# A vision tower on one core: the fourteen middle groups written out with constants instead of an engine loop

## The chip, the core and the metric

The kernel runs on one core of a Trainium2 chip. A core has five engines, each with its own instruction stream: TensorE (PE in the profile, with its weight loads as PEld), VectorE (DVE), ScalarE (ACT), GpSimd (POOL) and SyncE (SP), which here only starts transfers. The engines meet through semaphores: an instruction may wait until a counter has reached a value, and may raise a counter when it is done. The metric is the device time of the whole program in microseconds; less is better. The median of three runs before the change is 1822.97 us (1819.29 to 1828.12).

## What is computed

64 images of 224x224 are cut into 14x14 = 196 patches of 768 numbers each, 12,544 tokens in all. Cut to what matters:

```python
h = patches @ W.T + b                       # 768 -> 192 per token
n = layernorm(h)
q, k, v = n @ wq.T + bq, n @ wk.T + bk, n @ wv.T + bv   # 12 heads of 16
q, k = p_rope(q), p_rope(k)
h = h + softmax(q @ k.T) @ v @ wo.T + bo    # 196 x 196 for each image and head
m = layernorm(h)
e = argmax(m @ Wg + bg)                     # one of 4 experts per token
h = h + gelu(m @ W1[e] + b1[e]) @ W2[e] + b2[e]         # 192 -> 768 -> 192
```

## The kernel before

The program has two phases. Phase 1 does everything up to the choice of the expert. It works on groups of four images (784 tokens, seven tiles of 112 tokens), 16 groups in all, numbered 0 to 15 here. Phase 2 gathers the tokens of each expert in 101 tiles of 128 and runs the feed-forward part; it has engine loops of its own, over four tiles each, which the change leaves alone.

In phase 1 a group is a `Body`. It has four steps (`i`), one for each image, and each step has twelve slots, one for each head. In a slot TensorE makes the scores of a later head (`s_bank`, line 691), from which VectorE takes the row maximum (`nmax`, L1043), and the transposed scores of this head (`st_bank`, L709), whose exponential ScalarE takes (`prob`, L899); every fourth slot the probabilities are multiplied with v (`o_bank`, L721). Between these stand the jobs of `jobs_of`, an order written out by hand: the patch product, layer norm, q, k and v of the next group, and the output product, the residual and the choice of expert for the group before. So each of the 14 middle groups (1 to 14) runs the same jobs in the same slots. POOL computes the rotation of q and k and the last terms of their split into three bf16 parts; SP writes these parts to memory and reads them back stacked for the score products (lines 490 and 495), and loads the patches.

What an instruction waits for is a number worked out from the group: `wait(eng, sem, value)` at line 209 takes an int or an expression of registers. Five kinds of body exist: prologue, first (group 0), mid, last (group 15) and tail. `all_bodies` gives them to PE, ACT, DVE and POOL in this order. There the middle groups are an engine loop, seven passes over two groups each, because two buffers alternate:

```python
    with eng.Fori(0, (NG - 2) // 2) as pair:
        run(Body("mid", pair * 2 + 1, 1, pair, pair))
        run(Body("mid", pair * 2 + 2, 0, pair + 1, pair))
```

The loop's own instructions carry line 248: a count and a compare-and-branch at its end. Inside it the group number is a register, so the values that are waited for are computed by register instructions ahead of the waiting ones. SP has its own loop (line 552) of six passes, with the last two middle groups already written out after it, since the loads stop there.

Of the kernel before, what the change touches and what calls it, by code (L numbers as in the profile page):

```python
# [52 lines left out]
NG = B // GI  # L53
# [190 lines left out]
def all_bodies(eng, run):  # L244

    run(Body("prologue", 0, 0))
    run(Body("first", 0, 0))
    with eng.Fori(0, (NG - 2) // 2) as pair:
        run(Body("mid", pair * 2 + 1, 1, pair, pair))
        run(Body("mid", pair * 2 + 2, 0, pair + 1, pair))  # L250
    run(Body("last", NG - 1, 1))
    run(Body("tail", NG, 0))


def build(nc, xT, wtok, wqk, wv, wo, w1, b1, w2, btok, bqk, bv, bo, wg, bg, b2, rope_cos, rope_sin,
# [6 lines left out]
    with ExitStack() as whole:  # L262
# [47 lines left out]
        with ExitStack() as ctx:  # L310
# [120 lines left out]
            def _(sp):  # L431
# [67 lines left out]
                def run(bd):  # L499
                    g = bd.g  # L500
                    if bd.kind == "prologue":
                        for t in range(NT):
                            if t == 5:
                                stack(0, 0)
                            load_next(bd, 0, t)
                        for m in range(1, GI - 1):
                            stack(0, m)
                        return
                    if bd.kind == "tail":
                        store_rows(NG - 1, (NG - 1) % 2)  # L510
                        return
                    for i in range(GI):
                        if i == 0:
                            stack(g, GI - 1)
                        if bd.kind == "first":
                            prepare_phase2(i)
                        if i == 2 and bd.kind != "first":
                            store_rows(g - 1, 1 - bd.parity)

                        for t in A_TILES[i]:  # L520
                            if bd.kind == "last":
                                break
                            if isinstance(g, int) and g + 2 >= NG:
                                break
                            load_next(bd, i, t)
                        if i > 0 and bd.kind != "last":
                            stack(g + 1, i - 1)
# [21 lines left out]

                run(Body("prologue", 0, 0))  # L550
                run(Body("first", 0, 0))
                with sp.Fori(0, (NG - 2) // 2 - 1) as pair:
                    run(Body("mid", pair * 2 + 1, 1, pair, pair))
                    run(Body("mid", pair * 2 + 2, 0, pair + 1, pair))
                run(Body("mid", NG - 3, 1))
# [9 lines left out]
            def _(pe):  # L565
# [234 lines left out]

                pe.wait_ge(wtok_loaded, 32)
                all_bodies(pe, run)

            @block.scalar
            def _(act):
# [66 lines left out]
                def run(bd):  # L872
# [11 lines left out]
                    for i in range(GI):  # L884
                        image = bd.g * GI + i
                        start_up = bd.kind == "first" and i == 0
                        for slot in range(NH):
# [14 lines left out]
                            do_jobs(bd, i, slot, image)  # L902

                all_bodies(act, run)

            @block.vector
            def _(dve):
# [274 lines left out]
                def tile_table():  # L1182
# [29 lines left out]
                    dve.tensor_copy(tile_place[:, :], te[:, 2, :]).then_inc(table_made, 1)  # L1212

                all_bodies(dve, run)
                tile_table()

# [445 lines left out]
```

How the kernel before makes its waits and increments, by code:

```python
def wait(eng, sem, value):  # L209
    if not (isinstance(value, int) and value <= 0):
        eng.wait_ge(sem, value)
# [245 lines left out]
                def prepare_phase2(e):  # L458
                    low, high = w1[:, :, 0, :], w1[:, :, 1, :]
                    sp.dma_start(w1a_sb[0:KC, e, :], low[:, e, :]).then_inc(w1_loaded, 16)
                    sp.dma_start(w1a_sb[KC:128, e, :], high[0:128 - KC, e, :]).then_inc(w1_loaded, 16)
                    for f in range(2):
                        sp.dma_start(w1b_sb[64 * f:64 * f + 64, e, :],
                                     high[128 - KC:KC, e, f * HID // 2:(f + 1) * HID // 2]).then_inc(w1_loaded, 16)
                    row = (b1[0], low[0], low[64], high[128 - KC])[e]
                    sp.dma_start(shift_rows[NE * e:NE * e + NE], row).then_inc(w1_loaded, 16)
                    if e == 0:
                        sp.wait_ge(pool_set, 5)
                    for f in range(FILLS // NE * e, FILLS // NE * (e + 1)):
                        sp.dma_start(list_d.rearrange("(f p n) o -> f p (n o)", f=FILLS, p=128)[f],
                                     sentinels[:]).then_inc(filled if f else rows_stored[0], 16)
                    if e < NE - 1:
                        return
                    sp.wait_ge(filled, 16 * (FILLS - 1))
                    sp.dma_start(rows_d[NTOK:NTOK + 1, :], zero_row[:]).then_inc(rows_stored[1], 16)
# [430 lines left out]
                def chain(ins, s, value):  # L908
                    ins.then_inc(s, 1)
                    dve.wait_ge(s, value)
```

## Time and profile before

| | before |
|---|---|
| median of 3 runs | 1822.97 us |
| the profiled execution's own time | 1826.15 us |
| its span, from first to last instruction | 1824.3 us |
| instructions in the span | 50690 |
| PE matmul, busy | 1676.2 us (92%), 14254 matmuls |
| PE weight loads | 1389.1 us (76%) |
| DVE | 1166.8 us (64%) |
| ACT | 826.1 us (45%) |
| POOL | 978.1 us (54%) |
| mean granted TensorE clock | 0.964 of full speed |

How to read it: busy times of different engines overlap, since they work side by side. PE's busy time counts a matmul from its start to a modelled end, and matmuls overlap each other, so what counts on PE are stretches in which nothing starts. Phase 1 with its middle groups takes about the first 1250 us of the span, the last group and the start of phase 2 the time to 1400 us, and the expert tiles the rest. Granted clock 1.00 is 2.4 GHz, 0.50 is 1.2 GHz. A wait is named by the engine and line that ended it; "issue" is time in which the engine waited for nothing that the profile shows.

### The profile page before, as it was taken

What the parts mean: (1) busy time and instruction counts of PE and PEld (TensorE: products, weight loads), DVE (VectorE), ACT (ScalarE), POOL (GpSimd) and SP (SyncE); (2) the same over time, 40 slices, a digit from 0 to 9 for tenths busy, and PEclk for the clock granted to TensorE, in tenths of its full rate; (3) what the DMA queues carried; (4) which work ended last, traced back from release to release, by engine and by line L of the source; (5) the groups of instructions that cost most, each with busy time, mean ns of one, the idle gap of its engine ahead of it and who ended that gap; (6) DMA issues with size and microseconds to landing.
All of it is one profiled execution on the core that took longest, in us unless ns stands there. A gap on an engine that the chain in (4) does not pass through costs nothing. (4 is left out here: it accounts for less than half of the span.)

```text
span 1824.3 us, 50690 instructions
## 1 busy us (share of the span) xinstructions
PE 1676.2 (92%) x14254; PEld 1389.1 (76%) x14255; DVE 1166.8 (64%) x3765; ACT 826.1 (45%) x1916; POOL 978.1 (54%) x1537
## 2 busy tenths in 40 slices
PE   5699998999999999999999989998939999999999
PEld 4577777777777777778777777776529999999998
DVE  3466876878677677867868767776544444444443
ACT  1365655555455555555556555554312222222222
POOL 4254656556464555646556565562235555555554
PEclk9899999999999999999999999998659999999999
DMA  4454534435344444444434444434011111111111
GB/s 132 107 144 105 142 103 114 124 91 136 94 106 110 102 129 102 125 101 113 127 92 128 102 114 115 94 85 128 1 34 40 44 46 41 43 40 45 42 43 39
DMA packets 170136, 165.23 MB, mean 91 GB/s; under 512 B 122230, under 2 KB 139090, under 8 KB 169802
## 3 DMA queue, kind: packets, MB, share of 16 engines
q1 hardware_dynamic: 153514, 142.33, 31.0%
q0 software_dynamic: 13344, 19.74, 3.8%
q8 instruction: 105, 1.72, 0.4%
q10 hardware_dynamic: 3072, 0.61, 0.2%
q14 instruction: 101, 0.83, 0.2%
HBM read 113.43 MB, written 48.82 MB: 89 GB/s over the span
## 5 line engine op out<-in xcount | busy, mean ns | idle before, releaser
L1043 DVE TENSOR_REDUCE nmax<-s_bank 98x2 f32<-98x392 f32 x768 | 425.5, 562 | 233.6 <-PE s_bank L691 218.2
L899 ACT ACTIVATE prob<-st_bank 98x392 f32<-98x392 f32 x768 | 380.7, 496 | 412.9 <-PE st_bank L709 378.4
L691 PE MATMUL s_bank<-kst,qst 96*98 96x196 bf16 x1536 | 270.0, 259 | 44.1 <-DVE nmax L1043 24.6
L691 PEld LDWEIGHTS s_bank<-kst,qst 96*98 96x98 bf16 x1536 | 164.1, 126 | 144.7 <-DVE nmax L1043 73.1
L709 PE MATMUL st_bank<-qst,kst 98*98 98x196 bf16 x1536 | 257.6, 255 | 7.4 <-DMA qst<-nT 5.7
L1534 ACT ACTIVATE hT<-h_bank 128x768 f32<-128x768 f32 x101 | 81.8, 810 | 338.7 <-PE h_bank L1492 335.5
L1500 PE MATMUL y_bank<-x_sb,hT 128*128 x1212 | 214.1, 327 | 0.9 <-DVE y L1573 0.9
L1262 POOL TENSOR_TENSOR qkT<-qkT,part 96x448 f32<-96x448 f32 x105 | 108.3, 1032 | 194.3 <-ACT part L807 194.3
L1551 DVE TENSOR_SCALAR xn<-got 128x192 f32<-128x192 f32 x202 | 73.2, 403 | 192.8 <-DMA got<-token_rows,row_idx 192.6
L1500 PEld LDWEIGHTS y_bank<-x_sb,hT 128*128 128x128 f32 x1212 | 194.6, 191 | 1.6 <-issue 1.5
L709 PEld LDWEIGHTS st_bank<-qst,kst 98*98 98x98 bf16 x1536 | 157.7, 127 | 37.8 <-issue 24.1
L977 DVE CUSTOM_DVE_ANT_0 junk<-h,wg_sb 112x192 bf16<-112x192 f32 x448 | 181.7, 442 | 0.2
L721 PE MATMUL o_bank<-prob,v_sb 98*17 98x196 f32 x3072 | 174.7, 342 | 0.6 <-ACT prob L899 0.6
L612 PE MATMUL work<-wqk_sb,hnT 96*112 96x384 f32 x448 | 168.9, 500 | 5.6 <-ACT hnT L807 5.6
L1431 POOL DMA_INDIRECT got<-token_rows,row_idx x101 | 115.4, 1142 | 96.4 <-DVE hb L1556 74.9
L1447 POOL DMA_INDIRECT out_dram<-y,out_idx x101 | 105.5, 1044 | 110.1 <-POOL out_idx L1442 82.2
L1487 PE MATMUL h_bank<-xnT,w1a_now 128*128 128x128 f32 x1212 | 153.2, 277 | 1.2 <-ACT xnT L1526 1.2
L1487 PEld LDWEIGHTS h_bank<-xnT,w1a_now 128*128 128x128 f32 x1212 | 149.5, 193 | 2.1 <-ACT xnT L1526 2.0
L581 PE MATMUL work<-wtok_sb,x_sb 128*112 128x192 f32 x672 | 136.6, 341 | 8.8 <-DMA btok_sb<-btok_dram 8.8
L1284 POOL DMA_INDIRECT expert_lists<-tok_now,place_i x112 | 110.9, 991 | 40.9 <-issue 32.7
L587 PE MATMUL work<-wtok_sb,x_sb 128*112 128x192 f32 x672 | 129.2, 329 | 0.0
L1269 POOL TENSOR_TENSOR part<-qkT,part 96x448 bf16<-96x448 f32 x105 | 108.7, 1035 | 28.6 <-ACT part L807 28.2
(133 smaller groups left out, 2923.1 us busy)
## 6 DMA issues: line engine op xcount, KB each, us to landing
x_sb<-xT_dram SPq DMA_DIRECT2D x112, 336.0 KB, 3.4
parts<-part SPq DMA_DIRECT2D x384, 73.5 KB, 2.8
qst<-parts SPq DMA_DIRECT2D x384, 73.5 KB, 2.3
kst<-parts SPq DMA_DIRECT2D x384, 73.5 KB, 2.3
token_rows<-h SPq DMA_DIRECT2D x16, 594.1 KB, 4.7
x_sb<-w_dram SPq DMA_DIRECT2D x1, 2304.0 KB, 10.8
qst<-nT ACTq DMA_DIRECT2D x128, 4.6 KB
expert_lists<-tok_now,place_i POOLq DMA_INDIRECT x112
```

The source lines that it names most:

```text
L581: pe.matmul(bank[0:TP, 0:E], x_sb[:, t, j, :], wtok_sb[:, j, :], start=(j == 0), stop=False)
L587: mm = pe.matmul(bank[0:TP, 0:E], x_sb[:, t, j, :], wtok_sb[:, j, :], start=(j == 0), stop=(j == PJ - 1))
L612: mm = pe.matmul(bank[0:TP, 0:2 * E], hnT[0:KC + c, c, t * TP:(t + 1) * TP], wqk_sb[0:KC + c, c, :], start=(c == 0), stop=(c == 1))
L691: mm = pe.matmul(s_bank[hd % S_BANKS][0:QC, k * TOK:(k + 1) * TOK], qst[0:SK, f, s, k * QC:(k + 1) * QC], kst[0:SK, f, s, :], start=True, ...
L709: mm = pe.matmul(st_bank[hd % 2][0:QC, k * TOK:(k + 1) * TOK], kst[:, i, s, k * QC:(k + 1) * QC], qst[:, i, s, :], start=True, stop=True)
L721: mm = pe.matmul(o_bank[32 * q:32 * q + HD + 1, 0:TOK], v_sb[:, par, 2 * i + k, hd, :], prob[:, prob_of(i, hd), k, :], start=(k == 0), sto ...
L899: act.activation(prob[:, prob_of(i, slot), :, :], st_bank[slot % 2][0:QC, 0:2 * TOK].rearrange("p (k t) -> p k t", k=2), ACT.Exp, scale=fl ...
L977: ins = dve.tensor_tensor_reduce(junk[:, e, :], h2[:, par, t, 0:E], wg_sb[:, e, :], 1.0, 0.0, ALU.mult, ALU.add, logit[:, e, t:t + 1])
L1043: dve.tensor_reduce(nmax[:, :, stack_of(hd)], s_bank[hd % S_BANKS][0:QC, 0:2 * TOK].rearrange("p (k t) -> p k t", k=2), AX.X, ALU.max, neg ...
L1431: pool.indirect_dma_start(out=got[:, par, :], out_offset=None, in_=rows_d, in_offset=bass.IndirectOffsetOnAxis(ap=row_idx[:, par:par + 1]. ...
L1487: pe.matmul(h_bank[par][:, f, k * FT:(k + 1) * FT], w1a_now[:, par, j * 128:(j + 1) * 128], xnT[:, par, 0, :], start=(k == 0), stop=False)
L1500: mm = pe.matmul(y_bank[:, 0:E], hT[:, par, j, :], w2_sb[:, bass.ds(e, 1), j, :].rearrange("p e n -> p (e n)"), start=(j == 0), stop=(j == ...
```

## The change

Both engine loops over the middle groups become loops of the program that writes the kernel: the bodies of groups 1 to 14 stand one behind the other in each engine's instruction stream, with the group number a constant.

```diff
@@ all_bodies (PE, ACT, DVE, POOL)
     run(Body("first", 0, 0))
-    with eng.Fori(0, (NG - 2) // 2) as pair:
+    for pair in range((NG - 2) // 2):
         run(Body("mid", pair * 2 + 1, 1, pair, pair))
         run(Body("mid", pair * 2 + 2, 0, pair + 1, pair))
@@ block.sync (SP)
                 run(Body("first", 0, 0))
-                with sp.Fori(0, (NG - 2) // 2 - 1) as pair:
+                for pair in range((NG - 2) // 2 - 1):
                     run(Body("mid", pair * 2 + 1, 1, pair, pair))
                     run(Body("mid", pair * 2 + 2, 0, pair + 1, pair))
```

On PE, this is the end of the loop's second group before, where a pass ends and the next one begins at the loop's first instruction. `work` is a PSUM bank for the small products (here v), REGISTER_ALU computes a value that is waited for, and the two rows of L248 are the loop's:

```order
L709 MATMUL st_bank<-qst,kst 98x196 x2
L633 MATMUL work<-wv_sb,hnT 98x192 x4
L212 REGISTER_ALU
L691 MATMUL s_bank<-kst,qst 98x196 x2
L248 REGISTER_ALU
L248 COMPARE_AND_BRANCH
```

And the same place now, where group 2 ends and group 3 begins:

```order
L709 MATMUL st_bank<-qst,kst 98x196 x2
L633 MATMUL work<-wv_sb,hnT 98x192 x4
L691 MATMUL s_bank<-kst,qst 98x196 x4
L709 MATMUL st_bank<-qst,kst 98x196 x2
L581 MATMUL work<-wtok_sb,x_sb 112x192 x3
```

No matmul has moved against another. The branch and the register instruction are gone, and the score product that began a pass (the second two of the four L691) stands right behind the one that ended it.

On DVE the end of a pass before; `h` is the residual of the group before, L962 its moments, L1043 the row maxima:

```order
L1039 REGISTER_ALU
L1043 TENSOR_REDUCE nmax<-s_bank 98x2
L915 REGISTER_ALU
L957 TENSOR_TENSOR h<-work,h 112x2x192
L962 BN_STATS stats<-h 112x6 x2
L1039 REGISTER_ALU
L1043 TENSOR_REDUCE nmax<-s_bank 98x2
L248 REGISTER_ALU
L248 COMPARE_AND_BRANCH
```

And now:

```order
L1043 TENSOR_REDUCE nmax<-s_bank 98x2 x2
L957 TENSOR_TENSOR h<-work,h 112x2x192
L962 BN_STATS stats<-h 112x6 x2
L1043 TENSOR_REDUCE nmax<-s_bank 98x2 x2
L969 BN_AGGR h<-stats 112x2 x2
```

Again the work stands in the same order, without register instructions and without the branch.

## Rows read from the trace of the kernel before

**Rows 1.** By middle group: length; PE, PEld, DVE, ACT, POOL busy; clock; DMA share; GB/s.

```profile
238.70:316.70 78.00, 72.61 (x652) 57.72 (x650) 58.30 (x195) 44.61 (x109) 45.82 (x72) 1.00 0.44 112
316.70:392.40 75.70, 72.56 (x652) 57.86 (x651) 57.20 (x192) 43.11 (x106) 43.66 (x70) 1.00 0.43 110
392.40:471.20 78.80, 72.72 (x654) 57.81 (x651) 58.36 (x195) 44.56 (x109) 45.60 (x72) 1.00 0.46 112
471.20:551.60 80.40, 77.26 (x652) 61.08 (x651) 57.29 (x192) 43.23 (x106) 43.61 (x70) 0.94 0.43 104
551.60:630.30 78.70, 72.97 (x654) 57.86 (x651) 58.37 (x195) 44.43 (x109) 45.92 (x72) 1.00 0.45 111
...
706.00:784.00 78.00, 72.69 (x653) 57.76 (x651) 58.30 (x195) 44.62 (x109) 45.87 (x72) 1.00 0.46 116
...
859.70:937.90 78.20, 72.59 (x652) 57.73 (x650) 58.35 (x195) 44.50 (x109) 45.67 (x72) 1.00 0.45 113
...
1013.60:1092.60 79.00, 72.73 (x654) 57.83 (x651) 58.40 (x195) 44.68 (x109) 45.66 (x72) 1.00 0.46 114
1092.60:1169.80 77.20, 74.06 (x652) 58.65 (x651) 57.21 (x192) 43.12 (x106) 43.61 (x70) 0.98 0.43 107
1169.80:1245.50 75.70, 72.45 (x653) 57.81 (x651) 57.74 (x194) 43.71 (x108) 44.85 (x71) 1.00 0.36 83
```

**Rows 2.** The loop's own instructions by engine queue, line 248: min/median/max ns.

```profile
L248 PEldq COMPARE_BRANCH  x7: 76/4359/5249, 311.8 to 1243.0; - x7
...
L248 DVEq COMPARE_BRANCH  x7: 55/63/72, 314.5 to 1245.6; - x7
...
L248 POOLq COMPARE_BRANCH  x7: 40/53/53, 315.3 to 1246.4; - x7
```

**Rows 3.** PE's timeline where a pass ends: start, length, idle before in brackets.

```profile
314.04 0.33 PE L691 MATMUL s_bank<-kst,qst 96*98 96x196 bf16 x2
316.50 0.36 PE L691 MATMUL s_bank<-kst,qst 96*98 96x196 bf16 x2 [2.13 <-issue]
```

**Rows 4.** PE's timeline where group 1 becomes group 2, inside a pass.

```profile
238.32 0.50 PE L691 MATMUL s_bank<-kst,qst 96*98 96x196 bf16 x4
```

**Rows 5.** Idle time of PE before line 691 by cause: us, times.

```profile
  issue: 14.7, 6
```

**Rows 6.** DVE's timeline where the pass ends.

```profile
317.94 0.57 DVE L1043 TENSOR_REDUCE nmax<-s_bank 98x2 f32<-98x392 f32 x1 [2.96 <-issue]
```

**Rows 7.** The stretches of middle groups with a lower clock, columns as in rows 1.

```profile
472.20:475.60 3.40, 3.40 (x27) 2.12 (x26) 1.20 (x7) 0.83 (x2) 0.96 (x2) 0.50 0.44 109
...
509.70:516.50 6.80, 6.80 (x40) 5.48 (x41) 3.72 (x14) 1.64 (x4) 2.14 (x4) 0.50 0.55 150
...
1093.40:1096.80 3.40, 3.40 (x26) 2.11 (x25) 1.50 (x8) 0.76 (x3) 0.96 (x2) 0.50 0.41 95
```

**Rows 8.** Instruction queues in group 1, 163.1 to 238.7 us: packets, MB, share.

```profile
q8 instruction: 5, 0.08, 0.5%
q14 instruction: 6, 0.05, 0.3%
```

**Rows 9.** PE's waits in group 3, 316.7 to 392.4: us, times, longest.

```profile
PE s_bank L691 <- DVE nmax L1043: 1.3, 4, 0.3
PE work L677 <- DVE seen L1000: 0.9, 1, 0.9
PE work L623 <- POOL qk L1255: 0.4, 2, 0.2
```

**Rows 10.** PE's waits in group 0, 86.5 to 163.1, which is written with constants.

```profile
PE s_bank L691 <- DVE nmax L1043: 1.2, 4, 0.3
PE work L623 <- POOL qk L1255: 0.5, 1, 0.5
```

**Rows 11.** SP's waits in groups 1 and 2, 163.1 to 314.

```profile
SPq L438 <- DVE h L920: 10.1, 5, 2.9
SPq L307 <- POOL part L1269: 4.2, 4, 1.6
```

## The prediction, before the change was run

> **What bounds the kernel now.** I first cut the span into middle groups, from the first transposed-score matmul of one group to that of the next, and read the busy times of each [rows 1]. All engines do the same amount of work in each group: 652 matmuls, give or take two, and some 57 to 58 us of DVE. PE is the fullest, 72.6 of 75.7 us in group 3, against 57 on DVE, 43 on ACT and 44 on POOL. So a middle group costs what PE costs, 75.7 us, and what is to be seen is how far each group's length lies above this. Groups 3 and 14 are at 75.7 (so are 7, 9 and 11, which are not shown, and group 1 has 75.6). The even groups 2, 4, 6, 8, 10 and 12 are longer, at the same clock of 1.00 and with the same PE busy time. These are the groups at whose end the loop jumps back. Group 14 ends the loop without a jump and is not longer. Groups 5 and 13 are longer too, but with more PE busy time and a clock of 0.94 and 0.98.
>
> Then I looked at the place itself. Where a pass ends PE starts two score matmuls at 314.04 and the next two at 316.50, with 2.13 us of idle time put down to "issue": no semaphore was late [rows 3]. At the same place inside a pass, from group 1 to group 2, the same four matmuls stand as one block of 0.50 us [rows 4]. The view of line 691 counts six such idle times, 14.7 us together [rows 5]. The loop's own instructions say where they come from: PE's compare-and-branch took 4359 ns in the median and up to 5249, and 76 ns where the loop ends without a jump [rows 2]. PE's sequencer comes to the branch about 2.2 us before the matmuls already queued have started (311.8 in rows 2 against 314.04 in rows 3), so of the 4.36 us only the rest is seen. On DVE the branch itself shows 63 ns, but the next instruction has 2.96 us of "issue" before it [rows 6].
>
> **The change, part by part.**
>
> 1. Six taken branches go. The price is read from the group lengths [rows 1], each less the 75.7 us of a group without a jump: 2.3 (group 2), 3.1 (4), 3.0 (6), 2.3 (8), 2.5 (10), 3.3 (12), 16.5 us together. The idle time alone gives 14.7 [rows 5]; it is less because it counts from a modelled matmul end, while normally the next matmul starts before that end. I take 16.5. Nothing hides it: PE is the bounding engine, it stands still, and no later group makes up for it, since group 3, right behind a stall, needs 75.7 us like group 14, which has none before it. What is late next when PE does not stall? DVE stalls at its own branch for 2.96 us [rows 6], and that branch goes as well. The crossing without a branch, group 1 to 2, shows what then happens: PE goes straight on [rows 4].
>
> 2. The clock. It fell to half in three stretches of the middle groups [rows 7]. Two of them, at 472.2 and 1093.4, begin within 1.5 us of the end of a stall, and those are the two longest stalls, behind groups 4 and 12. Group 13 has nothing else wrong with it and is 77.2 - 75.7 = 1.5 us too long. Group 5 is 4.7 us too long and has both the stretch at 472.2 (3.4 us long) and one at 509.7 (6.8 us); by the 1.5 of group 13 the second one cost about 3.2. Without the stalls I expect the two short dips to go, 3.0 us. The one at 509.7 has no stall before it, so it may stay, go or come elsewhere: between 0 and 3.2 us, and I take half, 1.6. The Trainium skill (TensorE: Matmul & The Clock Gate, section "HAM oscillation — how this bites in real kernels") says that gaps in which PE idles make the clock gate throttle PE again, so that the next work starts cold. By that rule all dips behind stalls go; the trace agrees for two of the six stalls.
>
> 3. The register instructions go on every engine, on PE and DVE about one before each second or third piece of work. If they held PE up, a group with constants would wait less. Group 0 is such a group, and its PE waits 1.2 us, in four pieces, for the row maxima [rows 10]; group 3 with registers waits 1.3 us, in four pieces [rows 9]. So I take 0. The bounds: the three waits of PE shown for group 3 add up to 2.6 us [rows 9], and if constants took 1 us off each of 14 groups it would be 14 us; on the other side nothing that constants add is seen, 0. The 0.9 us wait for the choice of expert is a chain of vector operations, not of register ones, so most of the 2.6 cannot go.
>
> 4. SP loses its loop too. Its loop already ended after group 12: groups 13 and 14 are written with constants on SP, and group 14 has 75.7 us like group 3. So 0. Cover: in groups 1 and 2, with no jump in between, SP waited 10.1 us for DVE's patch sums to be ready and 4.2 us for POOL [rows 11], 14.3 us together or some 7 us of slack per group, so it stays ahead of PE also when PE no longer stalls. If it did not, PE would wait for the stacked parts.
>
> 5. What the change adds is code: each engine now reads 14 bodies once instead of two bodies seven times. In group 1 the two instruction queues moved 5 and 6 packets, 0.08 and 0.05 MB [rows 8], so the code is streamed in already while a pass runs, and the group without a jump still takes its 75.6 us. PE's stream therefore brings no new transfers. POOL may be another case: its branch took 53 ns [rows 2] and no "issue" time follows it, so its loop body seems to have been kept, and now it must be streamed as well. I cost that at 0: POOL is idle for 32 of 76 us of a group [rows 1], and in group 0, whose code is read once on every engine, PE waits for POOL's rotation 0.5 us [rows 10], against 0.4 in group 3 [rows 9]. If each new block of POOL's code came as late as DVE's after a branch, 2.96 us, see the rivals.
>
> The Trainium skill (Runtime: NRT & Kernel Launch, section "Instruction fetch mechanics") says that instructions are fetched ahead in sequence, that this is mostly hidden, and that a taken branch to a page outside the small window held forces a fetch before execution can go on. The trace shows both: the stall at each jump [rows 2, 3] and none in group 3. The page's "mostly" is the part that speaks against this change: its cost, if there is one, is already in the 75.7 us.
>
> **The sum.** The profiled execution took 1826.15 us (span 1824.3 and 1.85 around it). 1826.15 - 16.5 - 3.0 - 1.6 = 1805.0. The median of the runs shown is 3.2 us below the profiled one, about what one such dip costs; from the median it is 1822.97 - 16.5 - 3.0 = 1803.5. I say 1804.
>
> **Rivals.**
>
> - The stalls go, but the clock dips as often as before, only elsewhere. For it: the dip at 509.7 had no stall before it, and clock dips also stand at the start and around 1300 us. Against it: twelve of the fourteen middle groups show none. Time: 1826.15 - 16.5 = 1809.7, or 1806.5 from the median.
> - The register instructions did cost PE, somewhere that groups 0 and 3 do not show alike, because group 0 has other jobs. At 0.5 to 1 us of the 2.6 us of waits per group, 7 to 14 us more: 1790 to 1797.
> - No gain: PE runs straight into something that the stall covered, for instance SP's transfers, and waits there instead. For it: DVE and SP have some lag at any time. Against it: the crossings inside a pass. Time: 1823.
> - Slower: the instruction supply. With no body kept anywhere, one block of code per group arrives late on an engine that PE needs, at the 2.96 us that DVE lost after a branch [rows 6]: 14 x 2.96 = 41 us, so 1804 + 41 = 1845. It decides from 16.5 / 14 = 1.2 us per group on. For it: POOL and SP have never run middle groups without their loops, and more code is fetched over the whole program. Against it: PE, DVE and ACT stream within a pass already, and the odd groups show no loss.
>
> **Chances.** My forecast 0.66, the dips stay 0.16, the register instructions 0.10, no gain 0.04, slower 0.04. The range that should hold 8 in 10: from 1797 (the near end of the register rival) to 1812 (dips as before, and a little more). This measurement can tell about 0.5% from no change, 9 us, so faster means below 1814. Faster 0.92, within 0.5% 0.04, slower 0.04.
>
> **What would show it.** In the changed profile: all middle groups 75.7 us long, the even ones too, except where the clock falls; no "issue" idle time of some 2 us before line 691; no line 248; PE's waits for the row maxima in a middle group still about 1.3 us. A middle group clearly under 75.5 us would prove me wrong on the register instructions, an "issue" gap within a group or a long idle time on POOL with no releaser on the instruction supply, and low-clock stretches as many as before on the clock. The stretch after 1245 us should be as long as before, within the few us that the clock there may move.

## The result and the profile after

The changed kernel takes 1815.81 us in the median of 12 runs (1806.05 to 1821.9), the kernel before 1823.35 us in 12 runs beside it (1817.41 to 1835.15). The ratio is 0.9947, with a 95% interval from 0.9925 to 0.997. So it is faster, by 5.5 to 14 us; that is clear of no change, but well under 2%. I had said 1804 with a range of 1797 to 1812, a gain of 19 us: the direction was right, the size was not, and the measured time lies outside the range.

Two later comparisons of the same two kernels, on two other chips, gave ratios of 0.9919 (0.9893 to 0.9945) and 0.9923 (0.9896 to 0.9949), so about 14 us. Below it matters that the times of one and the same kernel spread over 15 us and more.

| | before | after |
|---|---|---|
| the profiled execution's own time | 1826.15 us | 1812.56 us |
| its span | 1824.3 us | 1810.7 us |
| instructions in the span | 50690 | 45441 |
| PE matmul, busy | 1676.2 us | 1680.7 us |
| DVE, ACT, POOL busy | 1166.8, 826.1, 978.1 us | 1160.2, 825.6, 973.1 us |
| packets of the two instruction queues | 105 and 101 | 90 and 77 |
| mean granted TensorE clock | 0.964 | 0.958 |

The same work is done with 5249 fewer instructions and less code fetched, not more, and at a lower mean clock. These are the middle groups of the changed kernel, in the columns of [rows 1]:

```profile
243.10:318.60 75.50, 72.39 (x654) 57.76 (x652) 57.69 (x194) 43.89 (x108) 43.99 (x71) 1.00 0.44 113
318.60:394.10 75.50, 72.36 (x653) 57.74 (x652) 57.57 (x195) 43.85 (x108) 44.02 (x71) 1.00 0.45 112
394.10:472.80 78.70, 75.55 (x653) 60.16 (x651) 57.46 (x195) 43.94 (x108) 44.24 (x71) 0.96 0.44 108
472.80:551.40 78.60, 75.50 (x653) 60.04 (x650) 57.50 (x194) 43.78 (x108) 44.19 (x71) 0.96 0.45 110
551.40:628.60 77.20, 73.97 (x653) 58.60 (x652) 57.49 (x194) 43.80 (x108) 44.56 (x71) 0.98 0.46 113
...
854.90:933.60 78.70, 75.58 (x653) 60.18 (x652) 57.46 (x194) 43.92 (x108) 44.26 (x71) 0.96 0.43 109
933.60:1010.60 77.00, 73.90 (x653) 58.56 (x651) 57.62 (x194) 43.89 (x108) 43.98 (x71) 0.98 0.43 110
```

Groups 2 and 3 are 75.5 us long, and so are the seven that are not shown, within 0.4 us. Group 2, which was 78.0 us in [rows 1], has lost its stall. Groups 4, 5, 6, 10 and 11 are longer by 3.2, 3.1, 1.7, 3.2 and 1.5 us, and each of them has a clock below 1.00. No other cause of length is seen in the middle groups.

PE's timeline where group 2 becomes group 3, the place that [rows 3] show of before:

```profile
318.24 0.50 PE L691 MATMUL s_bank<-kst,qst 96*98 96x196 bf16 x4
318.58 0.33 PE L709 MATMUL st_bank<-qst,kst 98*98 98x196 bf16 x2
```

It reads like [rows 4]: four score matmuls in one block and no idle time. In PE's idle time before line 691 the cause "issue" is gone, and the largest left is

```profile
  DVE nmax L1043: 20.5, 56
```

The five stretches of lower clock in groups 1 to 14, the counterpart of [rows 7]:

```profile
432.20:439.00 6.80, 6.80 (x43) 5.47 (x42) 3.19 (x14) 2.72 (x7) 1.85 (x4) 0.50 0.53 147
510.70:517.50 6.80, 6.80 (x42) 5.37 (x41) 3.18 (x13) 2.42 (x6) 1.99 (x4) 0.50 0.60 165
589.20:592.60 3.40, 3.40 (x27) 2.13 (x26) 2.12 (x11) 0.83 (x2) 1.13 (x3) 0.50 0.44 114
893.00:899.80 6.80, 6.80 (x42) 5.48 (x41) 3.15 (x13) 2.62 (x6) 1.89 (x4) 0.50 0.56 152
971.50:974.90 3.40, 3.40 (x27) 2.13 (x27) 2.20 (x11) 0.84 (x2) 1.02 (x3) 0.50 0.43 114
```

Take each start from its group's start: 432.2 - 394.1 = 38.1, 510.7 - 472.8 = 37.9, then 37.8, 38.1 and 37.9 us. All five begin at one place of the group. The one of before at 509.7, which I had left open, lies 38.5 us into group 5. PE's timeline ahead of the first of them in the changed kernel:

```profile
429.27 0.37 PE L691 MATMUL s_bank<-kst,qst 96*98 96x196 bf16 x2 [0.39 <-ACT prob L899]
429.47 0.33 PE L709 MATMUL st_bank<-qst,kst 98*98 98x196 bf16 x2
430.71 0.33 PE L677 MATMUL work<-seen,tri 112*112 112x4 f32 x2 [0.90 <-DVE seen L1000]
430.89 0.34 PE L678 MATMUL work<-seen,ones 112*112 112x4 f32 x2
```

And ahead of the one at 509.7 in the kernel before:

```profile
508.11 0.37 PE L691 MATMUL s_bank<-kst,qst 96*98 96x196 bf16 x2 [0.32 <-DVE nmax L1043]
508.32 0.34 PE L709 MATMUL st_bank<-qst,kst 98*98 98x196 bf16 x2
509.59 0.41 PE L677 MATMUL work<-seen,tri 112*112 112x4 f32 x2 [0.94 <-DVE seen L1000]
```

This is the wait for the choice of expert (`seen`, line 675 on PE), which every middle group has in both kernels: 14 times, 13.2 us together before and 11.9 us now ([rows 9] have one of them). In the changed kernel, after two idle times of 0.39 and 0.90 us with four small matmuls between, the clock falls 1.5 us after the second one ended; but only in five of fourteen groups that look alike.

Where the 13.6 us between the two profiled executions come from, by the lengths of the stretches: the start up to group 0 took 2.1 us less (86.5 and 84.4), group 0 took 6.7 us more (76.6 and 83.3; its code is the same), groups 1 to 14 took 13.5 us less (1082.4 and 1068.9), and the rest 4.7 us less (580.6 and 575.9). The start and the rest are counted with the 1.85 us outside the span. Only groups 1 to 14 are the change's own stretch. Group 0 contains the same 2 us wait for stacked parts in both, and after it the clock was low for 3.4 us in one profile and 13.7 us in the other.

### The profile page after: what moved, and what is told of

Same layout as the page of the kernel before. It is cut to its first block and busy times, and to the rows that moved or that the text cites. A ratio compares the mean times of both kernels' runs of the same rounds, so it can differ in the third digit from the quotient of the medians.

```text
span 1810.7 us, 45441 instructions
## 1 busy us (share of the span) xinstructions
PE 1680.7 (93%) x14254; PEld 1393.3 (77%) x14255; DVE 1160.2 (64%) x3765; ACT 825.6 (46%) x1916; POOL 973.1 (54%) x1537
## 5 line engine op out<-in xcount | busy, mean ns | idle before, releaser
L1043 DVE TENSOR_REDUCE nmax<-s_bank 98x2 f32<-98x392 f32 x768 | 421.0, 556 | 219.2 <-PE s_bank L691 206.8
L691 PE MATMUL s_bank<-kst,qst 96*98 96x196 bf16 x1536 | 269.8, 260 | 31.4 <-DVE nmax L1043 20.5
L691 PEld LDWEIGHTS s_bank<-kst,qst 96*98 96x98 bf16 x1536 | 164.7, 127 | 132.9 <-DVE nmax L1043 84.3
```

The lines of the kernel that those rows point to most:

```text
L691: mm = pe.matmul(s_bank[hd % S_BANKS][0:QC, k * TOK:(k + 1) * TOK], qst[0:SK, f, s, k * QC:(k + 1) * QC], kst[0:SK, f, s, :], start=True, ...
L1043: dve.tensor_reduce(nmax[:, :, stack_of(hd)], s_bank[hd % S_BANKS][0:QC, 0:2 * TOK].rearrange("p (k t) -> p k t", k=2), AX.X, ALU.max, neg ...
```

## The experiments

All ratios are to the kernel before, run on the same chip. The chips differ: the median of the kernel before is 1827.7 us on the one of the repeated kernel, the filled kernels and the two passes, 1832.6 us on that of the moved choice of expert and of the two half changes, 1833.51 us on that of the matmuls behind the wait. So times of two chips are compared by these ratios. A dip is a stretch at half clock, and "low" is the summed time at half clock within groups 1 to 14.

**The changed kernel again**

> The changed kernel once more, for a second profile and more times. Theory A (the branch stalls are gone in full, 16.5 us, and the registers give some 3 more, but TensorE's clock falls more often at the wait for the choice of expert, 38 us into a middle group): groups without a low clock take 75.45 us, each group with a dip 1.5 to 3.2 us more, every dip inside groups 1 to 14 starts about 38 us into its group; number and place of the dips differ from the first profile. Theory B (the gain is smaller for another reason, and the clock is chance alone): some groups without a dip are longer than 75.5 us. Median near 1815 in both.

Measured: 1814.22 us (12 runs), ratio 0.9919 (0.9893 to 0.9945). Groups 1 to 14 took 1068.9 us, to the tenth what the first profile had, but with the dips in other groups: 6, 7, 11, 13 and 14, all 37.8 to 38.2 us into the group. The nine other middle groups took 75.1 to 75.5 us. Theory A holds as far as it goes; that the idle time at this place is the cause is not shown by this.

**PE kept busy at the wait, without and with the loop**

```diff
                     bank, written = begin(bd, i, "route", 0)
+                    for n in range(5):
+                        pe.matmul(bank[0:TP, 256:256 + TP], tri[:, :], ones[:, :], start=True, stop=True)
                     pe.wait_ge(seen_made, group + 1)
```

> The changed kernel, in which PE does five matmuls without use into a free part of its bank just before it waits for the choice of expert, where it stood still for 1.1 us in each group. It adds about 0.96 us of PE work inside that wait, so the groups stay 75.45 us. Theory A: no low clock in groups 1 to 14, all 14 groups 75.4 to 75.6 us, time some 6 to 12 us below the changed kernel, 1804 to 1810. Theory B: the time is that of the changed kernel, 1815, or a little above.

> The same useless matmuls in the kernel with the loop. Theory A: no dips at the wait for the choice of expert; dips behind the longest branch stalls may stay (1.5 us each). The difference to the filled kernel without the loop is then the stalls and registers alone, with what clock they cost: 17 to 24 us, so about 1827 against 1806, or less where the loop kernel also gains by the filling. Theory B: the difference stays at about 8 us.

Measured: without the loop 1799.87 us (6 runs), ratio 0.9841 (0.98 to 0.9881). I had expected 1804 to 1810, so the gain is larger than theory A's: the kernel is 14 us faster than the changed kernel on the same chip, though it does 70 matmuls of no use more in groups 1 to 14 alone. Its groups 1 to 14 as one stretch, and group 4:

```profile
162.70:1218.70 1056.00, 1024.32 (x9243) 821.78 (x9241) 803.53 (x2703) 613.21 (x1499) 621.49 (x996) 1.00 0.44 112
...
389.00:464.40 75.40, 73.16 (x663) 58.71 (x661) 57.45 (x194) 43.79 (x108) 44.23 (x71) 1.00 0.44 112
```

The clock is 1.00 over the whole stretch, and 1056.0 is 14 x 75.43. PE has ten more matmul instructions in a group (663, since a matmul of this type shows as two) and 0.8 us more busy time, and the group is no longer for it. At the wait itself:

```profile
424.38 0.33 PE L711 MATMUL st_bank<-qst,kst 98*98 98x196 bf16 x2
424.55 1.16 PE L676 MATMUL work<-ones,tri 112*112 112x112 f32 x10
425.54 0.34 PE L679 MATMUL work<-seen,tri 112*112 112x4 f32 x2
```

From the scores to the first product of the choice (L679 here) it is 1.16 us, where the changed kernel had 1.24 with nothing in between. So 12.9 us of the changed kernel's groups 1 to 14 (1068.9 - 1056.0) were the clock's; its nine groups without a dip are as long as these, 75.41 us in the mean.

With the loop the same filling gives 1824.41 us (12 runs), ratio 0.9977 (0.9946 to 1.0007), not told apart from before. Its profile has no dip 38 us into a group either, but three of 6.8 us right behind branch stalls, 1.3 to 1.4 us into groups 3, 5 and 7. In the profiles groups 1 to 14 differ by 26.9 us (1082.9 and 1056.0), 9.8 of them for these three dips; the medians differ by 24.5 us, just over the 17 to 24 expected, and theory B's 8 us are out. So filling this wait pays only without the loop: with the loop the clock still falls behind the stalls.

**The same matmuls behind the wait**

```diff
                     bank, written = begin(bd, i, "route", 0)
                     pe.wait_ge(seen_made, group + 1)
+                    for n in range(5):
+                        pe.matmul(bank[0:TP, 256:256 + TP], tri[:, :], ones[:, :], start=True, stop=True)
```

> The changed kernel with the same five useless matmuls, but behind the wait for the choice of expert instead of ahead of it: as many matmuls as in the filled kernel, and the idle time stays. Theory A (it is the idle time at this wait that lets the clock fall): groups without a dip 0.96 us longer, 76.4, dips still there some 38 us into some groups, time 1815 + 13 = 1828. If it were the number of matmuls or the changed group length as such that kept the clock up: no dips, 1812.

Measured: 1827.85 us (12 runs), ratio 0.9958 (0.9927 to 0.9988). Groups without a dip took 76.1 to 76.7 us, and four had one. Groups 1 to 14 as one stretch, and the longest of the dips:

```profile
164.10:1247.50 1083.40, 1039.38 (x9243) 831.53 (x9242) 803.79 (x2703) 613.85 (x1499) 623.21 (x996) 0.99 0.44 109
...
354.30:364.50 10.20, 10.20 (x57) 8.72 (x56) 3.90 (x15) 2.30 (x5) 2.89 (x5) 0.50 0.44 120
```

It began 37.1 us into group 3. As many matmuls as in the filled kernel, the idle time left in place (0.91 us in group 3), and the dips are back. In the profiles 27.4 us lie between the two (1083.4 and 1056.0): the added matmuls explain 14, since a group without a dip grew by 1.0 us, and the dips 13. So in this kernel the dips 38 us into a group need the idle time at this wait, and not only a group of this length or with fewer matmuls. The time is less exact. Theory A had said 1828, and 1828 was measured, but by luck: the kernel before is 5.8 us slower on this chip than on that of the repeated kernel. By the ratios the kernel stands some 7 us above the changed one (0.9958 against 0.9919 and 0.9923), not 13, and 21 us above the filled one.

**The choice of expert one slot later**

```diff
-ROUTE = ((1, "hot", 10), (1, "seen", 11), (2, "route", 0), (2, "place", 1))
+ROUTE = ((1, "hot", 10), (1, "seen", 11), (2, "route", 1), (2, "place", 2))
```

> The changed kernel with the choice-of-expert product on PE one slot later (and VectorE's use of it one slot later), so that PE has other matmuls while VectorE finishes the chain; nothing is added. Theory A (this wait is what lets the clock fall, 38 us into a group): the wait of 1.1 us per group goes, 14 groups at about 74.4 us, and no dip 38 us into a group; 1815 - 15 - 10 = 1790. If only the wait counted and the clock did not: 1800.

> The same move in the kernel with the loop. Theory A: the difference to the same kernel without the loop shows what the loop costs where the wait for the choice of expert plays no part: 16.5 us of stalls, 3 to 4 us of registers, and 0 to 10 us of dips behind the stalls, so 1810 to 1820. Rival (the loop's stalls are worth only some 8 us): 1798.

Measured: without the loop 1820.19 us (12 runs), ratio 0.9948 (0.9925 to 0.997); with the loop 1851.29 us (6 runs), ratio 1.0113 (1.0076 to 1.015). Both expectations of the time failed: the groups became longer, not shorter. The small products take their three banks in the order of their jobs, so the move gives them other banks, and PE got a new wait, shown by the view of line 642 (the transpose of the attention output):

```profile
  DVE h L920: 16.1, 14
```

That is 1.15 us in each middle group, and the waits for the row maxima grew by another 0.9 us per group (25.8 us in the 14 groups against 13.3), so more was added than the 0.85 us that went, and the groups came to 76.7 us. What the pair shows all the same: in the kernel without the loop not one middle group has a dip (low: 0 us), and the times of 12 runs lie between 1818.5 and 1827.1. Idle times of up to 1.3 us at other places of the group did not bring the clock down here; the two of 0.39 and 0.90 us close together did in the changed kernel. And the loop costs 31 us here. In the profiles it is 27.9 us (1102.6 and 1074.7): 13.3 in the stalls, 5.8 in three dips, and 8.8, or 0.6 per group, in groups that have neither (77.1 to 77.6 us against 76.7). That last part is more than the 0.25 of the other kernels. That it is again the registers, which weigh more where DVE's answer is waited for, is likely but was not tested.

**Registers and branches apart: two passes of six groups**

```diff
+    with eng.Fori(0, 2) as twice:
+        for k in range(3):
+            run(Body("mid", twice * 6 + (k * 2 + 1), 1, twice * 3 + k, twice * 3 + k))
+            run(Body("mid", twice * 6 + (k * 2 + 2), 0, twice * 3 + (k + 1), twice * 3 + k))
+    run(Body("mid", NG - 3, 1))
+    run(Body("mid", NG - 2, 0))
```

> Groups 1 to 12 in an engine loop of two passes over six groups (one taken branch, registers in twelve groups), groups 13 and 14 with constants; SP all constants. Tells branches from registers. If the 0.25 us per group between 75.70 and 75.45 is the registers': groups without branch and dip take 75.7 up to group 12 and 75.45 for 13 and 14, one stall of 2.3 to 3.3 us at the end of group 6, in all 5 to 6 us above the changed kernel. If the registers cost nothing: 75.45 everywhere and 2.5 us above.

Measured: 1818.53 us (12 runs), ratio 0.995 (0.9917 to 0.9984), 4.3 us above the changed kernel on its chip, where 5 to 6 were expected; by the time alone this can't be told from the 2.5 us without a cost of registers, and the lengths decide. Groups 2, 6 and 13:

```profile
247.00:322.70 75.70, 72.42 (x653) 57.73 (x651) 57.65 (x194) 43.82 (x108) 44.91 (x71) 1.00 0.43 114
...
551.50:629.80 78.30, 72.62 (x652) 57.71 (x650) 58.36 (x195) 44.56 (x109) 45.66 (x72) 1.00 0.45 115
...
1096.80:1172.30 75.50, 72.43 (x653) 57.74 (x651) 57.70 (x194) 43.89 (x108) 44.46 (x71) 1.00 0.43 114
```

Within one kernel, the groups with registers and without a dip take 75.7 to 75.9 us, those with constants (13 and 14) 75.5, and the one taken branch, at the end of group 6, costs 2.6 us. So the registers cost about 0.2 us per group, and the branch costs what [rows 1] say.

**One engine or the others written out**

In the first the loop is kept on ACT, DVE and POOL, in the second on PE alone (an argument of `all_bodies` for each engine).

> Middle groups written out on PE (and SP), engine loop kept on ACT, DVE and POOL. If PE's own branch is what costs, the even groups lose their 2.3 to 3.3 us. If the branches of DVE and ACT, which stand still 3.0 and 2.0 to 2.5 us, come through as well, PE runs into a wait for the row maxima or the exponentials at the group's end: I expect most of it, about 2 us per pass, to stay, since PE has only two score banks to run ahead with. So even groups without a dip 77.3 to 78 us; 6 x 2 = 12 us above the changed kernel.

> The other way round: the engine loop kept on PE alone, written out on ACT, DVE, POOL and SP. PE's stall should stay in full, 2.1 to 3.2 us of issue idle time before line 691 six times, even groups 77.8 to 78.9 us, so 13 to 17 us above the changed kernel. If instead the stall came from all engines fetching code at once, it is shorter here, under 2 us. The registers on DVE and the others being gone, groups without a branch show whose registers cost the 0.25 us: 75.7 if PE's, 75.45 if the others'.

Measured: PE alone written out 1829.95 us (10 runs), ratio 0.9975 (0.9941 to 1.001). Here the stall moves across the group boundary: PE runs into the next group and stands there, waiting for a row maximum. DVE is late with it for no wait that the profile shows, ACT stands still for 3.9 us beside it, and in the 5 us around the place the queue q14 moved 4 packets of instructions, as many as in the whole of group 4. PE's timeline at the start of group 5, and DVE's at the same place:

```profile
477.18 0.37 PE L696 MATMUL s_bank<-kst,qst 96*98 96x196 bf16 x2 [2.75 <-DVE nmax L1048]
```

```profile
476.56 0.57 DVE L1048 TENSOR_REDUCE nmax<-s_bank 98x2 f32<-98x392 f32 x1 [4.00 <-issue]
```

Group 5 took 78.5 us at a clock of 1.00, group 9 77.2, and the groups without a stall or a dip 75.7 to 75.8. Summed over the six odd groups behind a jump, less their dips, some 11 us of stalls are left, about the 12 expected; but they stand in the odd groups, where I had looked for them in the even ones. In time the kernel stands some 10 us above the changed one by the ratios (0.9975 against 0.9919 and 0.9923).

All but PE written out 1828.29 us (10 runs), ratio 0.9984 (0.9952 to 1.0016). Its even groups took 77.2 to 78.4 us, 1.8 to 3.0 above the others, and the view of the score line has the idle time of [rows 5] again, one time fewer and shorter:

```profile
  issue: 10.7, 5
```

The stalls come to some 13 us here, less than the 16.5 of [rows 1], and most even groups are shorter than the 77.8 to 78.9 us expected. I had expected 13 to 17 us above the changed kernel; by the ratios (0.9984 against 0.9919 and 0.9923) it is 11 to 12. Its groups without a branch took 75.3 to 75.6 us although PE computes its values in registers, while in the other kernel, where PE has constants and the others registers, they took 75.7 to 75.8. The 0.25 us per group are thus not PE's but those of the engines that PE waits for. PE's waits for POOL's rotation in groups 1 to 14 show the largest part of it, before and in the changed kernel:

```profile
PE work L623 <- POOL qk L1255: 7.3, 35, 0.3
PE work L623 <- POOL qk L1255: 2.8, 15, 0.3
```

They are 2.8 us too with the loop on PE alone, and 8.1 us with PE alone written out.

So to get the gain, the loop has to go on all engines: the time of neither half can be told from that of the kernel before, since some 11 us of stalls are left with PE alone written out and some 13 with the others written out, of 14 to 16.5 with all the loops.

**How often the clock falls: more profiles**

> The kernel before once more, for a second profile of its clock. Its length without any dip is 1799.9 (filled kernel) + 16.5 (stalls) + 3.5 (registers) = 1820, so its median of 1823 to 1828 leaves 3 to 8 us for dips in groups 1 to 14, against some 13 in the changed kernel. I expect dips behind the longest stalls and now and then one 38 us into a group, together 3 to 8 us. Rival: the loop's profile on record was lucky and others lose as much as the changed kernel, 12 us.

> As the look before: a third profile of the loop kernel, 3 to 8 us of dips in the middle groups, or some 12 by the rival.

> As the two looks before: a fourth profile of the loop kernel, 3 to 8 us of dips in the middle groups, or some 12 by the rival.

> The changed kernel again, a third profile, beside two of the loop kernel on the same chip. Without low clock groups 1 to 14 take 1056 us here and 1075 to 1076 us in the loop kernel. Theory A (the clock falls at the same wait in both kernels, the loop only adds places of its own; the shortfall of the first comparison is chance of few runs): 1065 to 1070 us for groups 1 to 14 here, 1082 to 1099 in the loop kernel, ratio of the times 0.985 to 0.99. Theory C (written out, the kernel meets more dips than the loop does in its usual run): ratio again 0.992 to 0.995.

> A fourth profile of the changed kernel: 12 us of dips in groups 1 to 14 as in the two first, all about 38 us into their groups; with 0 to 6 us it would be chance how many there are.

> A fifth profile of the loop kernel: groups 1 to 14 take 1075.5 us and what the clock adds, so far 6 to 24 us, by theory A again more than 6.

> A sixth profile of the loop kernel, as the one before it; by theory C most profiles of it have at most 6 us of dips, and the four so far had bad luck.

Measured, with the profiles of before and of the changed kernel that are shown above (all in us). What the clock cost is read from PE's busy time in groups 1 to 14, since a dip makes both PE's work and the group longer by the same amount. Without a dip it is 1016.2 us with the loop (fifth profile, 1017.8, less the 1.6 of its one dip) and 1012.6 written out (14 times 72.33, the mean of the nine groups without a dip in the first profile):

| profile | its time | groups 1 to 14 | low | lost to the clock | length without that |
|---|---|---|---|---|---|
| loop, first | 1826.15 | 1082.4 | 13.7 | 6.6 | 1075.8 |
| loop, second | 1841.04 | 1088.4 | 30.7 | 14.1 | 1074.3 |
| loop, third | 1847.87 | 1094.3 | 41.0 | 18.9 | 1075.4 |
| loop, fourth | 1851.57 | 1099.4 | 51.2 | 24.0 | 1075.4 |
| loop, fifth | 1815.70 | 1075.8 | 3.4 | 1.6 | 1074.2 |
| loop, sixth | 1825.70 | 1082.4 | 17.1 | 8.1 | 1074.3 |
| changed, first | 1812.56 | 1068.9 | 27.3 | 12.9 | 1056.0 |
| changed, second | 1811.95 | 1068.9 | 27.3 | 13.0 | 1055.9 |
| changed, third | 1815.05 | 1069.0 | 27.3 | 12.9 | 1056.1 |
| changed, fourth | 1812.21 | 1072.5 | 34.1 | 16.3 | 1056.2 |

The third and fourth profile of the loop kernel took longer than all of its 17 other runs on that chip (1819.54 to 1843.91 us), so they say little of its usual run; the other four still range from 1.6 to 14.1 us lost. The last column hardly moves: outside the dips the change is worth 18.2 to 19.8 us in every profile.

Two groups of the loop kernel's fourth profile show what its worst case is: group 4 with a dip at the wait for the choice of expert and a stall at its end, and group 5 with a dip behind that stall:

```profile
403.20:484.70 81.50, 75.88 (x653) 60.19 (x650) 58.34 (x195) 44.80 (x109) 45.94 (x72) 0.96 0.43 107
484.70:563.60 78.90, 75.73 (x652) 60.14 (x651) 57.23 (x192) 43.13 (x106) 43.65 (x70) 0.96 0.42 108
```

The dips also stand at other places in the two kernels. In the four profiles of the changed kernel there are 21, all 37.7 to 38.2 us into their group, at the wait for the choice of expert. In the six of the loop kernel there are 29: 18 begin 0.5 to 1.4 us into a group behind a jump, two in the last microsecond before a group's end, and only nine 37.6 to 38.6 us into a group. Written out, the dips behind the jumps are gone, and the wait that all groups share meets one more than three times as often, 21 in 56 groups against nine in 84.

The third comparison of times, taken with the third profile of the changed kernel, gave 1813.07 against 1827.91 us, ratio 0.9923 (0.9896 to 0.9949). That is in the range of theory C (0.992 to 0.995) and outside that of theory A (0.985 to 0.99), though the interval touches it, and the fifth profile of the loop kernel, with 1.6 us lost, went against A's "more than 6" as well. But C's reason, that most profiles of the loop kernel lose at most 6 us, does not hold either: one of six did, and one came near with 6.6, and the mean of the six is 12.2 us, 7.6 without the two very slow ones, against 13.8 written out. So how much more the clock costs written out in a usual run is not known from the profiles. The medians allow an estimate: of the 18 to 20 us of the last column some 14 arrive in two comparisons and 7.5 in the first, so it is 4 to 6 us there and 11 to 12 in the first. My expectation for the second to fourth profile of the loop kernel, 3 to 8 us, was wrong, and so was the 12 us of dips as an upper end. The fourth of the changed kernel, with 16.3, was above the 12 expected, its dips where I had expected them.

What does not change is this: written out, the kernel loses 13 to 16 us to the clock in every profile, nearly the same each time.

## Why the prediction missed

1. **The six branches (step 1) held.** All even groups lost their stalls, no group has issue idle time before line 691, and the later groups did not give it back. The lengths without dips, 1075.8 and 1056.0 us, differ by 19.8 us: 16.5 for the branches and some 3.5 for the registers (14 times 75.70 less 75.45). The profile of before had rather long stalls; in the fifth and sixth profile of the loop kernel they add up to 14.5 and 14.4 us. That the branches of the other engines had to go as well is confirmed by the kernel in which they did not.

2. **The clock (step 2) is the step that failed**, in sign and size. I had counted the dips behind the stalls as a gain of 3.0 us and half of the one at 509.7 as 1.6 more. The dips behind the stalls did go. But the dip at 509.7, the one "without a stall before it", was the important one: it stood at a wait that each of the 14 groups has in both kernels. Instead of a gain of 4.6 us against the profile of before, the groups lost 12.9 where they had lost 6.6, which is 6.3 us the other way, and 19.8 - 6.3 are the 13.5 us by which they became shorter. Put into the sum of the prediction, 1826.15 - 16.5 - 3.5 + 6.3 = 1812.5, against the 1812.56 measured; the other stretches cancel. With the wait filled no dip was left in these groups, and the kernel took 1799.87 us. I had read the dip's length but not its place in the group; 509.7 - 471.2 = 38.5, and the rows of PE ahead of it would have shown the wait, whose 0.9 us I had even counted in step 3. The Trainium skill (TensorE: Matmul & The Clock Gate, section "HAM oscillation — how this bites in real kernels") says that a wait in which PE idles makes the clock gate throttle it again, so that the next work starts cold. I had applied this to the stalls alone. The gaps it speaks of are longer than those of this wait, and here the measurement decides: an idle time of 0.9 us, with one of 0.4 us shortly before it, was enough, and with the 0.9 us filled the dips were gone.

   The rival "the dips stay as often, only elsewhere" had this mechanism, with 1809.7 or 1806.5 us. It was too mild by its price, since it took no account of the dips costing more than before.

3. **The registers (step 3) were put at 0 and gave 3.5 us.** The comparison with group 0 was too coarse: a difference of 0.25 us in 75 disappears in two groups with different jobs, and I had set side by side only the waits for the row maxima there. In the 14 groups the waits for POOL's rotation fell from 7.3 to 2.8 us and those for the choice of expert from 13.2 to 11.9, while those for the row maxima fell by as much (18.1 to 13.3) as new ones for ACT's exponentials came (5.0). It is the registers of the engines that PE waits for that count; which of DVE, ACT and POOL has what part was not taken apart. This miss was in the kernel's favour.

4. **SP (step 4) and the instruction supply (step 5) held.** SP still waits 12.5 us in group 3 for DVE and POOL, and PE has no new wait for stacked parts there. A group still moves 5 and 4 packets of code, and the whole program 167 instead of 206. POOL shows no gap from code that now has to be streamed. (The rival "slower" counted SP among the engines that had never run middle groups without a loop; by step 4 it already had, in groups 13 and 14.)

5. **The baseline.** I had set the dip in the profiled run against the 3.2 us by which it lay above the median, and took the result for a kernel without other clock losses. The time of one execution also carries what the clock does in group 0 and at the end of phase 1: group 0 alone was between 76.0 and 86.5 us in the kernels above. A single profile of before was not enough to know what the clock costs on average.

What stays open: why a dip comes in some of 14 equal groups and not in others, and why the wait meets more of them once the stalls are gone. In the changed kernel they often come in two or three groups in a row, as in groups 4, 5, 6 and 10, 11. A group with a full dip is 78.65 us long and one without 75.45, and with the loop the stalls shift the groups as well. That this decides how many dips a run meets is a guess that no run tested. Also open is why the first comparison gave 7.5 us and the two others 14; the intervals overlap, and the spread of the dips is as large as this difference.

The best version found is the changed kernel with the wait filled, 1799.87 us, ratio 0.9841, 28 us under the kernel before on its chip.

## What to carry to other kernels

A taken branch of an engine loop whose body is long can cost an engine some microseconds, here on PE, DVE and ACT at the same place but not on POOL; read it as "issue" idle time at the loop's first instruction and as the difference between groups with and without a jump, and expect nothing from writing out one engine alone. When you remove a stall, look not only at the dips of the clock behind it but at the place of every dip within its group: one at a wait that all groups share can keep coming, and more often. A short wait of PE between small matmuls can be worth filling with matmuls that nobody reads, as long as they fit into the time in which PE would stand; behind the wait the same five cost 1.0 us per group. And take more than one profile before you price the clock.

## What the runs showed of the hardware

- Five useless matmuls per group, about 1.0 us together, put ahead of the wait, made the kernel 14 us faster, because half clock disappeared from 1056 us of work. The idle times they filled were 0.9 us long.
- The same five matmuls behind the wait left the dips in place, four in 14 groups, up to 10.2 us long.
- With the choice of expert one slot later, idle times of up to 1.3 us at other places brought no dip in 14 groups.
- PE's taken branch took 4.4 us in the median and up to 5.2, of which work already issued hid about 2.2; on DVE the branch itself is recorded with 63 ns, but the next piece of work came 2.96 us late [rows 6], and 4.00 us late in the kernel with PE alone written out. POOL, which has the fewest work instructions of the four in a group (72), showed no stall of its own.
- Values of waits that are computed in registers cost nothing that is seen on the engine that bounds the kernel (groups of 75.3 to 75.6 us with registers on PE alone), and some 0.25 us per group of about 75 us on the engines that it waits for.
